# Scores and places of all row groups computed in the expert stage, and one normalisation in place of two

### What is the reference?

```python
x = x + 0.5 * ffn(layernorm(x))          # f1
x = x + linear_attn(layernorm(x))        # its own _ln follows at once: x is normalised twice
x = x + 0.5 * ffn(layernorm(x))          # f2

def ffn(x):
    o = causal_softmax_attention(x @ w_qkv, heads=16) @ w_o
    h = layernorm(x + o, g1, b1)
    probs = softmax(h @ wg)              # scores of 8 experts
    w = top-2 of probs, scaled to sum 1
    y_e = gelu_tanh(h @ w1[e] + bb1[e]) @ w2[e] + bb2[e]
    return layernorm(h + sum_e w_e * y_e, g2, b2)

def linear_attn(q_x):
    xn = _ln(q_x, ln1_w, ln1_b)          # q, k, v, elu features, sums over heads, @ wo, then the MLP
    ...
```

### What does the change do?

The fronts leave the attention's list. The experts' stage gets two more steps at its start, -2 and -1, and the fronts of groups 0, 1, 2 and 3 are made in its steps -2, -1, 2 and 4, each group's sends in the step after. In f1, the second of the two normalisations takes its variance from the first one's (v / (v + eps) + eps, put as one factor on x - mean) and reads x itself; its moments are gone, and both square roots stand at one place of the step. In f1, POOL gathers the next quad's results ahead of the copy that waits for the last normalisation (norm5) instead of behind it.

```diff
-FRONT = [
-    (15, 2, "FT", 0, 0), (15, 4, "FT", 0, 1), (15, 8, "FP", 0, 0), (15, 10, "FT", 1, 0), (15, 12, "FT", 1, 1),
...
-    *((16, 69, "FD", b, t) for b in (1, 2) for t in range(8)),
-]
-PLACED_IN_ATTENTION = B - 1
...
+        def norm_twice(dve, out_tile, in_tile, m):
+            done(dve, "dev2", m)
+            nc.vector.reciprocal(ves[:, 2, m % 2, :], sds[:, 2, m % 2, :])
+            dve.drain()
+            for t in range(4):
+                last = nc.vector.tensor_scalar(out_tile(t), in_tile(t), mvs[:, 1, m % 2, t, 0:1], ves[:, 2, m % 2, t:t + 1],
+                                               ALU.subtract, ALU.mult)
+            last.then_inc(s["norm2"], 1)
...
+            FRONT_STEP = [-2, -1, 2, 4]
-            STEPS = range(QUAD + (C if linear else A))
+            STEPS = range(FRONT_STEP[0], QUAD + (C if linear else A))
...
             def group_at(n):
-                return PLACED_IN_ATTENTION if n == 0 else None
+                return FRONT_STEP.index(n) if n in FRONT_STEP else None
             def front_at(n):
-                return [] if group_at(n) is None else range(QUADS_OF)
+                g = group_at(n)
+                return [] if g is None else range(g * QUADS_OF, (g + 1) * QUADS_OF)
...
                                 if linear and k == 2:
                                     deviations(act, m, 1)
-                                if linear and k == 3:
                                     deviations(act, m, 2)
...
                                         moments(dve, lambda t: x[:, 4 * m + t, :], m, 1)
+                                        nc.vector.tensor_scalar(ves[:, 2, m % 2, :], mvs[:, 1, m % 2, :, 1], 1.0 + EPS, EPS * EPS,
+                                                                ALU.mult, ALU.add).then_inc(s["var2"], 1)
                                 if linear:
                                     if k == 3:
                                         norm(dve, lambda t: xn[:, 4 * m + t, :], lambda t: x[:, 4 * m + t, :], m, 1)
-                                        dve.drain()
-                                        moments(dve, lambda t: xn[:, 4 * m + t, :], m, 2)
                                     if k == 4:
                                         done(dve, "turned_z", m - 1)
-                                        norm(dve, lambda t: z[:, t, :], lambda t: xn[:, 4 * m + t, :], m, 2)
+                                        norm_twice(dve, lambda t: z[:, t, :], lambda t: x[:, 4 * m + t, :], m)
...
                         if linear:
+                            for m in quads_at(n + 1, A):
+                                gather(m)
                             for m in quads_at(n, C):
                                 done(pool, "norm5", m)
                                 nc.gpsimd.tensor_copy(four(xn, m), zx[:, :, :]).then_inc(s["xn_kept"], 1)
-                            for m in quads_at(n + 1, A):
-                                gather(m)
```

More of the change, by code:

```diff
@@ L108 @@
 PROJECTIONS = [("P", qk, c) for qk in range(2) for c in range(2)]
-BANKS_OF = {"ST": 2, "P": 1, "V": 1, "FT": 1, "FZ": 1}
-UNIT_KINDS = ("S", "MT", "OT", "FP", "FL", "FR")
-FRONT = [
[5 rows of a table removed]
-    *((15, 43 + 3 * t, "FD", 0, t) for t in range(8)),
[3 rows of a table removed]
-    *((16, 69, "FD", b, t) for b in (1, 2) for t in range(8)),
-]
-PLACED_IN_ATTENTION = B - 1
+BANKS_OF = {"ST": 2, "P": 1, "V": 1}
+UNIT_KINDS = ("S", "MT", "OT")
 def schedule():
@@ L141, in schedule @@
             order.append((n + 3, "L", 0, 0))
-        for place_, (d, kind, x, y) in enumerate(STEP):
-            order += [(b, front_kind, i, 0) for step_, at, front_kind, b, i in FRONT if (step_, at) == (n, place_)]
+        for d, kind, x, y in STEP:
             if kind[0] == "P" and kind != "PV":
@@ L173 @@
 VALUES_BANK = {(it.n, it.x): it.eu for it in SCHEDULE if it.kind == "V"}
-FRONT_UNIT = {(it.n, it.kind): it.du for it in SCHEDULE if it.kind in ("FP", "FL", "FR")}
-FRONT_BANK = {(it.n, it.kind, it.x): it.eu for it in SCHEDULE if it.kind in ("FT", "FZ")}
 BEGUN = {n: 2 + max(it.eu for it in SCHEDULE if it.kind == "ST" and it.n == n) for n in range(GROUPS)}
@@ L375, in program @@
         part = sb("part", [P, 2, NT])
[L376 to L377 removed]
+        mvs, ves, sds = sb("mvs", [P, 6, 2, 4, 2]), sb("ves", [P, 6, 2, 4]), sb("sds", [P, 6, 2, 4])
         each_block = dict.fromkeys(("x_turned", "xt_made", "gelu", "down", "y_made"), TOTAL)
@@ L383, in program @@
         late_quad = dict.fromkeys(("turned_f", "otf_ready", "f_product", "f_summed", "turned_zf", "htf_ready", "scored",
-                                   "centred"), QUADS_OF)
+                                   "centred"), QUAD)
         each_group = dict.fromkeys(("chosen", "ranked", "placed", "ex_ready"), GROUPS_OF)
-        each_group.update(ranked=1, unranked=1)
+        each_group.update(unranked=GROUPS_OF)
         each_place = {"up": TOTAL * UP_BANKS}
@@ L408, in each, with moments @@
             return column.rearrange("p (t a) -> p t a", a=1).to_broadcast([P, column.shape[-1], E])
-        def moments(dve, source, m, i, kept=None):
-            j = i if kept is None else kept
+        def moments(dve, source, m, i):
             for t in range(4):
@@ L415, in moments @@
             for t in range(4):
-                nc.vector.bn_aggr(mvs[:, j, m % 2, t, :], st6[:, t, :])
+                nc.vector.bn_aggr(mvs[:, i, m % 2, t, :], st6[:, t, :])
             dve.drain()
-            nc.vector.tensor_scalar(ves[:, j, m % 2, :], mvs[:, j, m % 2, :, 1], EPS, None, ALU.add).then_inc(s["var" + str(i)], 1)
-        def deviations(act, m, i, kept=None):
-            j = i if kept is None else kept
+            nc.vector.tensor_scalar(ves[:, i, m % 2, :], mvs[:, i, m % 2, :, 1], EPS, None, ALU.add).then_inc(s["var" + str(i)], 1)
@@ L422, in deviations, with norm @@
+        def deviations(act, m, i):
             done(act, "var" + str(i), m)
-            nc.scalar.activation(sds[:, j, m % 2, :], ves[:, j, m % 2, :], ACT.Sqrt).then_inc(s["dev" + str(i)], 1)
-        def norm(dve, out_tile, in_tile, m, i, kept=None):
-            j = i if kept is None else kept
+            nc.scalar.activation(sds[:, i, m % 2, :], ves[:, i, m % 2, :], ACT.Sqrt).then_inc(s["dev" + str(i)], 1)
+        def norm(dve, out_tile, in_tile, m, i):
             done(dve, "dev" + str(i), m)
-            nc.vector.reciprocal(ves[:, j, m % 2, :], sds[:, j, m % 2, :])
+            nc.vector.reciprocal(ves[:, i, m % 2, :], sds[:, i, m % 2, :])
@@ L429, in norm @@
             dve.drain()
             for t in range(4):
-                last = nc.vector.tensor_scalar(out_tile(t), in_tile(t), mvs[:, j, m % 2, t, 0:1], ves[:, j, m % 2, t:t + 1],
+                last = nc.vector.tensor_scalar(out_tile(t), in_tile(t), mvs[:, i, m % 2, t, 0:1], ves[:, i, m % 2, t:t + 1],
                                                ALU.subtract, ALU.mult)
             last.then_inc(s["norm" + str(i)], 1)
-        def row_kind(m):
-            g = m // QUADS_OF
-            return 6 + g if g < PLACED_IN_ATTENTION else 4
+        def norm_twice(dve, out_tile, in_tile, m):
[6 more added lines that the diff above has]
+            last.then_inc(s["norm2"], 1)
@@ L440, in row_moments @@
         def row_moments(dve, m):
-            moments(dve, lambda t: xn[:, 4 * m + t, :], m, 4, row_kind(m))
+            moments(dve, lambda t: xn[:, 4 * m + t, :], m, 4)
         def normalise_rows(dve, m):
-            norm(dve, lambda t: o[:, 4 * m + t, :], lambda t: xn[:, 4 * m + t, :], m, 4, row_kind(m))
+            norm(dve, lambda t: o[:, 4 * m + t, :], lambda t: xn[:, 4 * m + t, :], m, 4)
         def shift_rows(pool, m):
@@ L670, in _ @@
                             last.then_inc(unit_full, 1)
[L671 to L698, removed]
                         elif it.kind == "OT":
@@ L765, in _ @@
                             nc.scalar.activation(ot[:, it.x, :], bank(SUM_BANK), ACT.Copy).then_inc(sum_out, 1)
[L766 to L783, removed]
                         elif it.kind == "OT":
@@ L807, in _ @@
                         n = it.n
[L808 to L812, removed]
                         if it.du is None or it.kind == "OT":
@@ L840, in _ @@
                                     partial[:, :, 0, :], partial[:, :, 1, :], ALU.max).then_inc(joined, 1)
-                        elif it.kind == "FP":
-                            for q in range(2):
-                                m = 2 * n + q
-                                last = nc.vector.tensor_tensor(four(xn, m), four(xn, m), quad((at // BANK) + q), ALU.add)
-                            last.then_inc(unit_done[it.du % 2], 1)
-                            dve.drain()
-                            for m in (2 * n, 2 * n + 1):
-                                row_moments(dve, m)
-                        elif it.kind == "FL":
-                            logits = ps[:, at:at + TILES_OF * E].rearrange("p (t e) -> p t e", e=E)
```

(69 more changed lines are left out.)

9 lines of the change are left out of this document (removed), and 7 rows, old and new, of the table FRONT.

### What does the profiler show before the change?

How to read it: one execution, slowest core, us unless ns; L and a number is a source line. 1 busy time by engine, 2 the same in 40 slices (tenths; PEclk the granted TensorE clock), 3 DMA queues, 4 the chain that set the end, 5 groups by cost and what they waited for, 6 DMA issues and landing times. The chain is left out here.

```text
span 2331.4 us, 36473 instructions
## 1 busy us (share of the span) xinstructions
PE 1613.3 (69%) x11170; PEld 956.9 (41%) x11170; DVE 1507.1 (65%) x4600; ACT 1195.4 (51%) x2883; POOL 705.4 (30%) x930
## 2 busy tenths in 40 slices
PE   3589999998808556657433345999999985287771
PEld 1223333333408555546412222333433342287671
DVE  5658888888503288678777946788888855133332
ACT  2147776877406445635422121777777762254440
POOL 2012222322461423321333210223232226342333
PEclk9569998999558878878766665899999985698895
DMA  2472121210018753525100003030303000498881
GB/s 76 83 166 40 26 40 25 35 22 1 18 38 267 236 155 106 159 71 167 57 10 9 0 10 49 19 45 20 45 20 45 8 1 27 135 306 283 256 282 39
DMA packets 132059, 198.30 MB, mean 85 GB/s; under 512 B 21106, under 2 KB 95900, under 8 KB 131868
## 3 DMA queue, kind: packets, MB, share of 16 engines
q1 hardware_dynamic: 91736, 164.35, 26.3%
q0 software_dynamic: 8192, 16.79, 2.3%
q10 hardware_dynamic: 31940, 14.85, 2.2%
HBM read 137.96 MB, written 33.31 MB: 73 GB/s over the span
## 5 line engine op out<-in xcount | busy, mean ns | idle before, releaser
L761 ACT ACTIVATE f_pt<-ps 128x512 f32<-128x512 f32 (+3 forms) x1536 | 659.6, 502 | 317.0 <-PE ps L714 309.9
L828 DVE CUSTOM_DVE_ANT_0 f_junk<-ps,sb_mask 128x256 bf16<-128x256 f32 (+3 forms) x1024 | 450.9, 485 | 131.9 <-PE ps L657 128.5
L714 PE MATMUL ps<-f_qt,f_ka 32*128 32x512 f32 (+3 forms) x1536 | 454.0, 461 | 33.4 <-ACT f_pt L761 30.4
L657 PE MATMUL ps<-f_ka,f_qs 32*128 32x512 f32 (+3 forms) x1536 | 353.8, 468 | 71.6 <-DMA f_ka<-f_raw 40.1
L728 PE MATMUL ps<-f_pt,f_va 128*9 128x512 f32 (+3 forms) x3072 | 350.5, 531 | 15.5 <-POOL f_pt L904 15.5
L834 DVE TENSOR_REDUCE f_partial<-ps 128x2 f32<-128x1024 f32 x256 | 309.4, 1219 | 30.5 <-PE ps L657 28.7
L714 PEld LDWEIGHTS ps<-f_qt,f_ka 32*128 32x128 f32 x1536 | 209.5, 193 | 227.3 <-ACT f_pt L761 180.5
L1264 ACT ACTIVATE f_experts_h<-ps,f_experts_wb 128x128 f32<-128x128 f32 x736 | 209.3, 374 | 146.4 <-PE ps L1155 134.9
L657 PEld LDWEIGHTS ps<-f_ka,f_qs 32*128 32x128 f32 x1536 | 152.7, 197 | 310.5 <-DVE f_partial L834 81.2
L1165 PE MATMUL ps<-f_experts_wb,f_experts_h 128*128 128x128 f32 x1472 | 221.5, 299 | 61.0 <-DVE f_experts_yb L1399 43.7
L902 POOL TENSOR_TENSOR sb_gate<-sb_cst 128x1 f32<-128x1 f32 x256 | 49.4, 193 | 680.3 <-ACT f_pt L761 680.1
(11 more groups left out here) (176 smaller groups left out, 2138.0 us busy)
## 6 DMA issues: line engine op xcount, KB each, us to landing
f_experts_wb<-weights SPq DMA_DIRECT2D x184, 578.0 KB, 5.4
f_experts_xb<-rows_in SPq DMA_DIRECT2D x184, 64.0 KB
rows_out<-f_experts_yb ACTq DMA_DIRECT2D x184, 64.0 KB
f_qs<-f_hi SPq DMA_DIRECT2D x256, 32.0 KB
f_ka<-f_hi SPq DMA_DIRECT2D x256, 32.0 KB
rows_in<-sb_mask SPq DMA_DIRECT2D x4, 1472.0 KB
f_xt<-sb_ft SPq DMA_DIRECT2D x8, 512.0 KB, 2.9
f_qs<-f_raw SPq DMA_DIRECT2D x128, 32.0 KB
```

Source lines behind the costliest of these rows:

```text
L657: last = nc.tensor.matmul(ps[:, c0:c0 + kk1 - kk0], qs[strip(h), g, i * P:(i + 1) * P], ka[strip(h), g, kk0:kk1], start=True, stop=True)
L714: nc.tensor.matmul(bank(bank_at(it, a), width), ka[strip(h), g, j * P:(j + 1) * P], qt[strip(h), n % 2, c0:c0 + width], start=True, stop=T ...
L761: nc.scalar.activation(pt[:, slot(n, it.x), head_of(it, a), 0:width], bank(bank_at(it, a), width), ACT.Exp, scale=SCALE).then_inc(bank_don ...
L828: last = nc.vector.tensor_tensor_reduce(junk[:, it.du % 2, a, 0:width], ps[:, at + a * BANK:at + a * BANK + width], mask[:, BANK - width:B ...
```

### How fast was the old version?

| what | us |
|---|---|
| median of 3 runs (2331.86 to 2348.89) | 2335.47 |
| the profiled execution, its own time | 2333.16 |
| its span in the trace | 2331.4 |
| PE / DVE / ACT / POOL busy in it | 1613.3 / 1507.1 / 1195.4 / 705.4 |
| mean granted PE clock | 0.814 of full speed |

### Did it help?

Run time went down by 4.0%.

| | before | after |
|---|---|---|
| median of 4 runs, us | 2342.18 (2331.86 to 2350.19) | 2238.78 (2235.47 to 2246.22) |
| ratio after to before | | 0.9596, 95% interval 0.9548 to 0.9645 |
| the profiled execution, its own time, us | 2333.16 | 2240.21 |
| its span, us | 2331.4 | 2238.5 |

A forecast was written before the change was run, and what follows sets the result against it. The prediction took the seam before each experts' stage to wait for POOL alone, and f1's linear steps to be held up by the late gather. Its terms, -82 -16 -45 -16 +32 +10 = -117, gave 2218 us, range 2165 to 2260.

The forecast's parts named there:

- the seam waits for POOL's sends alone: Between attention and the experts' stage: POOL's 32 sends at 1.26 us, from 654 to 694 us, hold up the first block.
- 35 us for the serial front, the first result 41 us earlier, 8 us from lighter steps 0 and 1: At both experts' stage starts: group 3's chain takes 35 us; first results 41 us earlier, -82 together; steps 0 and 1, -16 together.
- a gather that waits for the copy behind the last normalisation holds up the next step; -45: In f1's linear stage: the late gather delays DVE's next step by some 12 us; moved ahead, about -45 over five steps.
- second moments and separate square root; -16: In f1's normalisations: dropping the second moments and their separate square root gives about 2 us a quad, -16.
- the late fronts cost +32 in f1: In f1's full steps: the fronts of groups 2 and 3 take about 20 us of DVE each, +32.
- +10 for bubbles in f2: In f2's experts' stage: sends standing behind POOL's wait for a normalisation leave bubbles, +10.
- The feared other side: Fronts in steps 2 and 4 serialise PE, ACT, DVE, 35 us each of four; gathers still wait; ends near 2345; slower: 0.03.
- the sum of -117 us: Whole kernel: seams -82, first steps -16, gather -45, normalisation -16, f1's late fronts +32, f2's bubbles +10.

### Why the prediction held, and which of its steps were off

The main cause: before, each of the two expert stages could begin only when POOL had issued 32 indirect DMAs (1.26 us each) behind attention, with all other engines idle, and attention's last step was stretched by the fronts of three groups. The change takes both away. In the profiles it gains 68 us in f1 and 58 us in f2, counted from the end of attention's third batch to the first gather of the experts' results; it gives back 38 us in the rest of f2, and in the rest of f1 pays as much for two fronts among full steps as its early gather and single normalisation bring. Measured: 2342.18 to 2238.78 us, ratio 0.9596 (0.9548 to 0.9645). The forecast was 2218 us, 2165 to 2260.

- **Step: the seam waits for POOL's sends alone.** Shown. With the kernel before left as it was and only the sends of groups 1 to 3 put into the experts' steps 0, 1 and 2, the ratio was 0.9754 (0.969 to 0.9818), and the way from attention's end to the first gather fell by 43 and 40 us. Moving all fronts and sends without the other two parts gave 0.9771 (0.9702 to 0.9841). So the move of the fronts out of attention, the larger part of the edit, earned nothing measurable by itself: it shortens attention's last batch by 50 us a block (154 to 104), and pays 30 us for the serial front and sends ahead of the first block and 26 to 41 us in later steps. By the stages of one profile each it even cost some 31 us: 80 us gained by the sends alone, 49 by fronts and sends. The forecast did not part the two. No run joined the sends alone with the early gather and the single normalisation, so whether that would beat the whole change stays open.
- **Step: 35 us for the serial front, the first result 41 us earlier, 8 us from lighter steps 0 and 1.** Mis-sized. The chain was taken from group 3's front, which ran beside blocks (33 us). Alone it takes 24 us (597.5 to 621). Counted from the end of attention's third batch, the first result came 54 us earlier in f1 and 47 in f2, and steps 0 and 1 lost 14 and 12 us. Seams and first steps together were forecast at 98 us and gave 127.
- **Step: a gather that waits for the copy behind the last normalisation holds up the next step; -45.** The mechanism is right: with the gather put back behind that copy, f1's stage grew by 31 us, and DVE's waits for gathered results in steps 5 to 9 were 50 us in place of 14. The size is off: quads that open a group still wait for the last stores (8.7 us in step 6).
- **Step: second moments and separate square root; -16.** Too large by the stages: 5 us with the early gather, 9 without. The forecast took 2 us for each of eight quads; with the moments put back, six of the steps 3 to 9 were longer by 1.1 to 1.9 us and one was shorter. The whole times of the same two comparisons differ by 20 and 7 us; why the first is so much more than the stages show stays open.
- **Step: the late fronts cost +32 in f1.** Nearly right: 40 us with only fronts and sends moved, which is the forecast's own two fronts of 20 us without the 8 us that it took off and gave no reason for. They do not cost that everywhere: with those two fronts in steps 0 and 1 instead of 2 and 4, f1's stage after the first gather fell by 55 us, for 18 more before it.
- **Step: +10 for bubbles in f2.** This is the one that failed: 38 us. The forecast named the cause (sends behind POOL's wait for a normalisation) and priced it as a small delay. Each of the two late groups' rows came so late that PE stood for 10 us. With all sixteen sends ahead of that wait, f2's stretch from its first gather to the end fell from 279 to 254 us, and PE waited for no rows; the kernel's ratio, 0.9585 (0.955 to 0.962), did not show this gain. The other 14 us of the 38 were not taken apart further; with those fronts in steps 0 and 1 the stretch was 250 us, at 20 us more ahead of it.
- **The feared other side**, 35 us for each of four late fronts, did not come: behind the first gathers they took back 79 us in all (40.5 in f1, 38.3 in f2), about 20 for each.

So the sum of -117 us met a drop of 103 in the medians and 93 in the profiled executions by large errors of both signs: the seams and first steps were worth 29 us more than forecast, f2's steps cost 28 more, and gather, normalisation and f1's fronts together fell 29 us short. That leaves 88 us; the other 5 of the 93 lie in batches of attention that the change does not touch. That the total came this near is in part luck.

In f1 the two halves can be seen in the steps. From the first outer product of one quad to that of the next, steps 3 to 9 took 61, 79, 71, 79, 70, 69 and 59 us before, and 70, 84, 78, 67, 62, 58 and 57 after: three longer while fronts and sends are about, four shorter once only the early gather and the single normalisation are left. With the gather put back behind the copy, these four took 78, 69, 67 and 58: 27 of the 33 us by which they are shorter go with the gather.

### What carries over to other kernels?

An engine that issues many small indirect DMAs one by one is a seam of its own when the next stage has to wait for all of them: send first only what the next stage reads first, and issue the rest beside its work. Before moving a whole chain to get its sends off a seam, try moving the sends alone. In an engine's in-order list, put what another engine waits for ahead of anything that can wait itself; and price a chain that will run alone from its own instructions, not from a copy of it that ran in company.

### What did the runs show of the hardware?

Some of the small operations on DVE that make a group's places take four to eleven times as long while POOL works on wide tiles. In the changed kernel's timeline of DVE, the front of group 0 (POOL idle) and that of group 1 (POOL in its gain and shift):

```profile
619.14 0.17 DVE L488 TENSOR_SCALAR sb_start<-sb_start 128x8 f32<-128x8 f32 x1
...
619.97 0.23 DVE L495 TENSOR_TENSOR sb_slot<-sb_slot,sb_chosen 128x64 f32<-128x64 f32 x1
620.27 0.22 DVE L497 TENSOR_REDUCE sb_first<-sb_slot 128x8 f32<-128x64 f32 x1
...
620.69 0.23 DVE L500 TENSOR_TENSOR sb_took<-sb_slot,sb_first 128x64 f32<-128x64 f32 x1
...
641.01 1.86 DVE L488 TENSOR_SCALAR sb_start<-sb_start 128x8 f32<-128x8 f32 x1
...
644.28 1.20 DVE L495 TENSOR_TENSOR sb_slot<-sb_slot,sb_chosen 128x64 f32<-128x64 f32 x1
645.55 0.22 DVE L497 TENSOR_REDUCE sb_first<-sb_slot 128x8 f32<-128x64 f32 x1
...
645.97 0.85 DVE L500 TENSOR_TENSOR sb_took<-sb_slot,sb_first 128x64 f32<-128x64 f32 x1
```

and POOL's operations at that time:

```profile
641.57 1.27 POOL L428 TENSOR_TENSOR sb_o<-sb_o,sb_rows 128x512 f32<-128x512 f32 x1
642.92 1.26 POOL L430 TENSOR_TENSOR sb_o<-sb_o,sb_rows 128x512 f32<-128x512 f32 x1
644.13 1.26 POOL L428 TENSOR_TENSOR sb_o<-sb_o,sb_rows 128x512 f32<-128x512 f32 x1
645.47 1.27 POOL L430 TENSOR_TENSOR sb_o<-sb_o,sb_rows 128x512 f32<-128x512 f32 x1
```

Three operations that took 0.17, 0.23 and 0.23 us alone took 1.86, 1.20 and 0.85 us beside POOL, and they end within 0.1 us of the end of an operation of POOL: 642.87 and 642.84 us, 645.48 and 645.39, 646.82 and 646.74. A reduction between them, with one input, kept its 0.22 us. The Trainium skill, "SBUF — State Buffer", section "Who interferes with whom", says that GpSimd shares one pair of ports with DVE as an exclusive lock, that DVE needs it in a 2-port mode or, against a GpSimd instruction that reads SBUF, with two SBUF inputs, and that whoever issues first holds it for the whole instruction. The trace agrees by these common ends and by the reduction; but the first of the three begins 0.56 us ahead of POOL's operation by its record and yet ends with it. No run here took POOL's work away to show it as the cause.
